# Mixture output steps of batches 0 and 1 among the causal attention tiles of batches 2 and 3

**Trace summary.** The page is one execution under the profiler, slowest core; times in us unless marked ns, Lnnn a source line. Parts: engine busy times, 40 slices in busy tenths (PEclk is TensorE's granted clock), DMA queues, the critical chain, the costliest instruction groups (busy, mean ns, idle before and its releaser), DMA issues.

```text
span 544.3 us, 7002 instructions
## 1 busy us (share of the span) xinstructions
PE 463.2 (85%) x2368; PEld 366.5 (67%) x2368; DVE 326.2 (60%) x825; ACT 242.7 (45%) x507; POOL 240.7 (44%) x196
## 2 busy tenths in 40 slices
PE   2776699999999889843998966979998989789797
PEld 1666488888778467732786645957786579646596
DVE  5667766644754476766343847774774700589943
ACT  1454555667676457411335331024543358234441
POOL 2396756778778424121686574133430000234420
PEclk9578789999999989955899995978995899989989
DMA  8500000000000370000000000020000000000001
GB/s 354 209 1 0 0 2 1 2 0 2 0 2 0 131 335 1 0 2 0 0 2 1 1 1 0 1 107 1 1 0 2 0 1 1 0 1 0 2 0 40
DMA packets 2195, 16.39 MB, mean 30 GB/s; under 512 B 368, under 2 KB 1008, under 8 KB 1264
## 3 DMA queue, kind: packets, MB, share of 16 engines
q1 hardware_dynamic: 2160, 15.94, 7.3%
HBM read 15.42 MB, written 0.52 MB: 29 GB/s over the span
## 4 chain that ended last, share of the span: by engine, by line
PE 49%; DVE 19%; POOL 18%; issue 9%; ACT 3%; DMA 1%; POOLq 0%; DVEq 0%; ACTq 0%
POOL rounded_scores L408 10%; POOL rounded_probsT L408 5%; PE banks L728 5%; PE banks L765 4%; PE banks L735 3%; PE banks L866 3%; PE banks L867 3%; PE banks L868 3%; PE banks L915 3%; DVE ln_h L1415 2%; DVE smax L1636 2%; DVE ln_stats L1399 2%; PE banks L1009 2%; PE banks L1061 2%; PE banks L958 2%
## 5 line engine op out<-in xcount | busy, mean ns | idle before, releaser
L361 POOL TENSOR_TENSOR ln_rstd<-ln_var_eps,half_neg 128x2 f32<-128x2 f32 x32 | 22.6, 706 | 145.7 <-DVE ln_var_eps L1404 145.6
L1586 DVE TENSOR_TENSOR scores<-region,banks 128x512 f32<-128x512 f32 x64 | 43.8, 687 | 49.0 <-POOL rounded_scores L408 23.5
L408 POOL TENSOR_TENSOR rounded_scores<-scores,rounded_probsT 128x512 fp32r<-128x512 f32 x43 | 55.9, 1300 | 17.5 <-ACT rounded_probsT L1282 17.5
L1275 ACT ACTIVATE region<-banks 128x512 f32<-128x512 f32 x68 | 40.6, 598 | 39.5 <-PE banks L659 36.5
L1209 ACT ACTIVATE scores<-scores 128x512 f32<-128x512 f32 x48 | 30.3, 631 | 53.5 <-DVE scores L1637 30.5
L735 PEld LDWEIGHTS banks<-in_first,scores 128*128 128x128 f32 x192 | 25.3, 152 | 35.1 <-issue 17.7
L1282 ACT CAST rounded_probsT<-scores 128x512 fp32r<-128x512 f32 x64 | 39.2, 613 | 6.0 <-DVE scores L1586 6.0
L1433 DVE SCALAR_TENSOR_TENSOR in_first<-banks,tanh_gain,in_first 128x256 f32<-128x256 f32 x32 | 15.2, 475 | 41.6 <-PE banks L986 30.7
L735 PE MATMUL banks<-in_first,scores 128*128 128x128 f32 x192 | 32.1, 294 | 9.4 <-ACT scores L1209 5.5
L1303 ACT CAST rounded_probsT<-scores 128x512 fp32r<-128x512 f32 x32 | 19.8, 620 | 43.0 <-PE banks L868 26.1
L1738 DVE TENSOR_TENSOR scores<-banks,hT 128x512 f32<-128x512 f32 x32 | 21.7, 689 | 23.6 <-POOL rounded_scores L427 12.4
(11 more groups left out here) (291 smaller groups left out, 1245.0 us busy)
## 6 DMA issues: line engine op xcount, KB each, us to landing
in_moe0a<-p_moe0a SPq DMA_DIRECT2D x1, 2176.0 KB, 12.0
in_moe0b<-p_moe0b SPq DMA_DIRECT2D x1, 2176.0 KB, 16.7
w_high<-p_mixw SPq DMA_DIRECT2D x1, 2080.0 KB, 8.1
in_moe0a<-p_moe2a SPq DMA_DIRECT2D x1, 2048.0 KB, 12.6
in_moe0b<-p_moe2b SPq DMA_DIRECT2D x1, 2048.0 KB, 17.6
w_high<-p_gqa SPq DMA_DIRECT2D x1, 1408.0 KB, 5.6
in_first<-p_first SPq DMA_DIRECT2D x1, 1228.0 KB, 5.4
in_attn<-p_attn SPq DMA_DIRECT2D x1, 993.0 KB, 7.3
```

The source lines that it names most:

```text
L408: tt(Hlo[i % 3], mid[:, i % 2, :], Hhi[i % 3].bitcast(F32), ALU.subtract).then_inc(sig["h_lo"], 1)
L1275: A(H1[:, i % 2, :], PS[:, 6 + i % 2, :], ACT.Gelu_apprx_tanh).then_inc(sig["h1"], 1)
L1586: tt(Hg[:, i % 2, :], H1[:, i % 2, :], PS[:, 4 + i % 2, :], ALU.mult).then_inc(sig["hg"], 1)
```

**Timings so far.**

- median of 3 runs: 541.29 us (541.24 to 541.32)
- profiled execution: 546.06 us, span 544.3 us
- TensorE busy: 463.2 us, 85%
- VectorE busy: 326.2 us, 60%
- ScalarE busy: 242.7 us, 45%
- GpSimd busy: 240.7 us, 44%
- chain that ended last: TensorE 49%, VectorE 19%, GpSimd 18%, issue 9%
- residual additions (L1433, VectorE, x32): 475 ns each
- VectorE, 320 to 337 us: busy 12.7 of 17 us
- TensorE, 320 to 337 us: busy 8.1 of 17 us
- TensorE, 337 to 355 us: busy 17.6 of 18 us

**Reference program.**

```python
rw = gating(h)                                      # [4, 256, 16]
q = einsum('bte,bted->btd', rw, einsum('btc,ecd->bted', h, q_proj))   # k, v likewise
scores = where(causal, einsum('bqd,bkd->bqk', q, k) / sqrt(64), -inf)
attn = einsum('bqk,bkd->bqd', softmax(scores), v)   # [4, 256, 64]
mixed = attn[:, :, None, :] * rw[..., None]         # [4, 256, 16, 64]
y = einsum('bted,edc->btc', mixed, o_proj)          # [4, 256, 128]
x = x + tanh(g_ffn[1]) * y                          # then layernorm and block 4
```

**Change tried.** The mixture's steps become a function `mix_step` on TensorE and on VectorE. Steps 0 to 7 (batches 0 and 1) are called in pairs behind the parts of tiles 4 to 7, and steps 8 to 15 with the two that drain them behind the tail as before. The scores of the tail move from banks 4 and 5 to 3 and 7, the transposed probabilities are all in bank 6, and the attention of batches 2 and 3 goes to bank 2, which batches 0 and 1 use before it; waits on the copies that free a bank go with this. The first gate broadcasts wait for the last projection unit, not for the tail's last scores, and VectorE now waits for its copy of batch 1's attention ahead of the tail. No arithmetic changes.

```diff
--- before.py
+++ after.py
@@ -264,7 +264,8 @@
 
 
         EARLY3, ATT3 = NT // 2, E1 + 6
-        SBANK3, TBANK3 = [1, 0, 1, 0, 4, 5, 4, 5], [6, 6, 6, 6, 6, 7, 6, 7]
+        TAIL3 = 4
+        SBANK3, TBANK3 = [1, 0, 1, 0, 3, 7, 3, 7], 6
         LBANK = 7
         GATES5 = 8
         POS1 = OPEN1 + 9
@@ -307,7 +308,7 @@
 
         def abank3(b):
 
-            return (2, slice(b * T, (b + 1) * T)) if b < 2 else (b, slice(0, T))
+            return 2, slice(b % 2 * T, (b % 2 + 1) * T)
 
         def tile3(i, turn):
 
@@ -792,24 +793,14 @@
                     pe.wait_ge(sig["v3_set"], 1)
                 if t >= 2:
                     pe.wait_ge(sig["s3_sub"], t - 1)
-                if t == EARLY3:
-
-                    pe.wait_ge(sig["xe_set"], UNITS3)
                 mm(bank(SBANK3[t])[:, 0:keys], qT3[0:D1, b, j * P:(j + 1) * P], kT3[0:D1, b, 0:keys],
                    start=True, stop=True).then_inc(sig["s3_mm"], 1)
 
             def probs_transpose3(t):
                 pe.wait_ge(sig["s3_norm"], t + 1)
-                if t <= EARLY3:
-
-                    pe.wait_ge(sig["vT_set"], 1) if t == 0 else pe.wait_ge(sig["PT3_set"], t)
-                elif t == EARLY3 + 1:
-
-                    pe.wait_ge(sig["vT_set"], 2)
-                else:
-                    pe.wait_ge(sig["PT3_set"], t - 1)
+                pe.wait_ge(sig["vT_set"], 1) if t == 0 else pe.wait_ge(sig["PT3_set"], t)
                 for k in range(t % 2 + 1):
-                    m = tr(bank(TBANK3[t])[:, k * P:(k + 1) * P], S3[:, t % 4, k * P:(k + 1) * P], ident)
+                    m = tr(bank(TBANK3)[:, k * P:(k + 1) * P], S3[:, t % 4, k * P:(k + 1) * P], ident)
                 m.then_inc(sig["PT3_mm"], 1)
 
             def attend3(t):
@@ -818,10 +809,7 @@
                 pe.wait_ge(sig["v3_set"], b // 2 + 1)
                 if j == 0:
 
-                    if b in (0, 3):
-                        pe.wait_ge(sig["qk_set"], 1 if b == 0 else 2)
-                    else:
-                        pe.wait_ge(sig["a3_set"], b)
+                    pe.wait_ge(sig["qk_set"], 1) if b == 0 else pe.wait_ge(sig["a3_set"], b)
                 k2, cols = abank3(b)
                 for k in range(j + 1):
                     m = mm(bank(k2)[:, cols][:, j * P:(j + 1) * P], v3d[:, b, k, :],
@@ -884,39 +872,48 @@
                         probs_transpose3(i - 2)
                     if EARLY3 <= i - 3:
                         attend3(i - 3)
+                    if i < EARLY3 + TAIL3:
+                        mix_step(2 * (i - EARLY3))
+                        mix_step(2 * (i - EARLY3) + 1)
+                for i in range(2 * TAIL3, B * E1 // 4 + 2):
+                    mix_step(i)
+
+            def mix_step(i):
+
                 n = E1 // 4
-                for i in range(B * n + 2):
-                    b = due(i, 11)
-                    if b is not None:
-                        ln_T(4, b)
-                    b = due(i, 13)
-                    if b is not None:
-                        queries(4, b)
-                    if i < B * n:
-                        b, k = divmod(i, n)
-                        pe.wait_ge(sig["s3_sub"], NT) if i < 2 else pe.wait_ge(sig["mix_set"], i - 1)
-                        for q in range(2):
-                            p = 2 * k + q
-                            m = mm(bank(4 + i % 2)[:, q * T:(q + 1) * T], pair16[:, p * P:(p + 1) * P],
-                                   gT3[:, b * T:(b + 1) * T], start=True, stop=True)
-                        m.then_inc(sig["bp_mm"], 1)
-                    if 2 <= i < B * n + 2:
-                        v = i - 2
-                        b, k = divmod(v, n)
-                        pe.wait_ge(sig["mix_set"], v + 1)
-                        if k == 0:
-                            if b < 2:
-                                side_free(3, b)
-
+                b = due(i, 11)
+                if b is not None:
+                    ln_T(4, b)
+                b = due(i, 13)
+                if b is not None:
+                    queries(4, b)
+                if i < B * n:
+                    b, k = divmod(i, n)
+                    pe.wait_ge(sig["xe_set"], UNITS3) if i < 2 else pe.wait_ge(sig["mix_set"], i - 1)
+                    for q in range(2):
+                        p = 2 * k + q
+                        m = mm(bank(4 + i % 2)[:, q * T:(q + 1) * T], pair16[:, p * P:(p + 1) * P],
+                               gT3[:, b * T:(b + 1) * T], start=True, stop=True)
+                    m.then_inc(sig["bp_mm"], 1)
+                if 2 <= i < B * n + 2:
+                    v = i - 2
+                    b, k = divmod(v, n)
+                    pe.wait_ge(sig["mix_set"], v + 1)
+                    if k == 0:
+                        if b < 2:
+                            side_free(3, b)
+
+                            pe.wait_ge(sig["v3_set"], 2)
+                        else:
                             pe.wait_ge(sig["a3_set"], B)
-                        for q in range(2):
-                            p = 2 * k + q
-                            for j in range(2):
-                                m = mm(bank(b)[:, j * C:(j + 1) * C],
-                                       mixT[:, v % 4, q * T + j * P:q * T + (j + 1) * P],
-                                       w("o3")[:, p * C:(p + 1) * C], start=(p == 0 and j == 0),
-                                       stop=(p == E1 // 2 - 1), skip_group_check=True)
-                        m.then_inc(sig["mix_used"], 1)
+                    for q in range(2):
+                        p = 2 * k + q
+                        for j in range(2):
+                            m = mm(bank(b)[:, j * C:(j + 1) * C],
+                                   mixT[:, v % 4, q * T + j * P:q * T + (j + 1) * P],
+                                   w("o3")[:, p * C:(p + 1) * C], start=(p == 0 and j == 0),
+                                   stop=(p == E1 // 2 - 1), skip_group_check=True)
+                    m.then_inc(sig["mix_used"], 1)
 
             def experts5():
                 pe.wait_ge(load["moe2"], 16)
@@ -1172,7 +1169,7 @@
 
                 if t >= 2:
                     act.wait_ge(sig["a3_mm"], t - 1)
-                copy(PT3[:, t % 2, 0:ks], PS[:, TBANK3[t], 0:ks]).then_inc(sig["PT3_set"], 1)
+                copy(PT3[:, t % 2, 0:ks], PS[:, TBANK3, 0:ks]).then_inc(sig["PT3_set"], 1)
 
             def units(s):
                 lag = LAG[s]
@@ -1744,30 +1741,38 @@
                     if i == UNITS3 - 1:
                         outputs3(0)
                 outputs3(1)
+                dve.wait_ge(sig["a3_set"], 2)
                 for i in range(EARLY3, NT + 1):
                     if i < NT:
                         masked3(i)
                     if EARLY3 <= i - 1:
                         normalise3(i - 1)
+                    if i < EARLY3 + TAIL3:
+                        mix_step(2 * (i - EARLY3))
+                        mix_step(2 * (i - EARLY3) + 1)
                 for b in (2, 3):
                     outputs3(b)
                 dve.wait_ge(sig["a3_set"], B)
+                for i in range(2 * TAIL3, B * E1 // 4):
+                    mix_step(i)
+
+            def mix_step(i):
+
                 n = E1 // 4
-                for i in range(B * n):
-                    if i < B * n:
-                        b = i // n
-                        dve.wait_ge(sig["bp_mm"], i + 1)
-                        if i >= 4:
-                            dve.wait_ge(sig["mix_used"], i - 3)
-                        ab = aT3[:, b, :].unsqueeze(1).broadcast_to([P, 2, T])
-                        tt(heads(mixT[:, i % 4, :], T), heads(PS[:, 4 + i % 2, :], T), ab, ALU.mult)\
-                            .then_inc(sig["mix_set"], 1)
-                    b = due(i, n + 3)
-                    if b is not None:
-                        residual(3, b, ready=("mix_used", (b + 1) * n))
-                    b = due(i, n + 5)
-                    if b is not None:
-                        ln_norm(4, b)
+                if i < B * n:
+                    b = i // n
+                    dve.wait_ge(sig["bp_mm"], i + 1)
+                    if i >= 4:
+                        dve.wait_ge(sig["mix_used"], i - 3)
+                    ab = aT3[:, b, :].unsqueeze(1).broadcast_to([P, 2, T])
+                    tt(heads(mixT[:, i % 4, :], T), heads(PS[:, 4 + i % 2, :], T), ab, ALU.mult)\
+                        .then_inc(sig["mix_set"], 1)
+                b = due(i, n + 3)
+                if b is not None:
+                    residual(3, b, ready=("mix_used", (b + 1) * n))
+                b = due(i, n + 5)
+                if b is not None:
+                    ln_norm(4, b)
 
             def router5():
                 dve.wait_ge(sig["r5_mm"], 1)
```

**After the run.** Run time went down by 0.77%.

The changed kernel takes 538.15 us as the median of 17 executions (532.61 to 542.26), the kernel before 541.83 us (17 executions in the same rounds). The ratio is 0.9923, with a 95% interval of 0.9899 to 0.9948: faster by 0.8%, 3.7 us by the medians. The forecast was 537.2 us, with a range of 534.8 to 540.0.

What follows compares the result with a forecast made beforehand. VectorE, partly held by GpSimd, was taken to pace the causal tail and TensorE the mixture steps behind it. Saving 6.8 us less 2.7 us of longer tail gave 4.1 us off 541.3: 537.2 us, range 534.8 to 540.0.

Steps and rivals of the forecast that it cites:

- TensorE's saving behind the tail: Mixture steps behind the causal tail: TensorE does steps 0 to 5 earlier, so six pitches of 1.13 us, 6.8 us, leave.
- VectorE's cost in the tail: Causal tail: eight multiplies, 5.6 us, and batch 0's residual, about 1.4 us, end it only 2 to 3 us later.
- GpSimd's hold on VectorE: Causal tail: VectorE's tensor-scalar operations end when a GpSimd operation ends; tile 5's normalisation took 3.18 us, tile 7's 0.35 us.
- the holds being filled: Causal tail: multiplies reading banks run while GpSimd works, filling time tensor-scalar operations spend waiting; otherwise the tail ends 7 us later.
- TensorE's clock: Last transposes of the tail: TensorE, kept busier, should hold a higher clock than 0.50.
- The slower side: Tail grows over 8 us if GpSimd holds up multiplies or TensorE keeps half clock; about 543 us, slower chance 0.08.

**Why the prediction was right, and which terms were off.**

The main cause of the gain is the placement: six of TensorE's sixteen output products, with seven of its gate broadcasts, left a stretch in which TensorE had next to no free time (busy 19.47 of 19.90 us) and went into one in which it was idle for over half the time (busy 7.54 of 15.83 us). The stage, from the first masked score of tile 4 to the next block's first score product, fell from 35.73 to 31.38 us, 4.35 us, and the kernel from 541.83 to 538.15 us, ratio 0.9923. With the same banks and waits but all steps behind the tail it took 542.81 us, with a stage of 35.77 us: nothing was left of the gain. A profile of each kernel alone would have told 13.5 us; 9 us of that lie in unchanged work. In what follows the tail is the first part of the stage, up to VectorE's first multiply behind the last attention copy, and the late steps are the rest, up to the next block's first score product.

Point by point:

- **TensorE's saving behind the tail.** Six pitches (a pitch is one gate broadcast and one output product, 1.13 us), 6.8 us, were forecast; 7.56 us were measured. The pitch is the same in both traces (0.24 + 0.89 us). What was missed is the start: before, the first output products waited for a multiply and began 1.26 us behind it (338.42 against 337.16 us), and now those of step 6 lie ready and begin 0.10 us ahead of the first late multiply (337.17 against 337.27 us), 1.36 us sooner. Against that, this first group ran at TensorE's lower clock and took 1.43 us instead of 0.89 us, 0.54 us. 6 x (0.24 + 0.89) + 1.36 - 0.54 is 7.6 us.
- **VectorE's cost in the tail.** 7.0 us of added work were forecast (eight multiplies of 0.70 us and 1.4 us for the residual), and 2.7 us of it as seen at the tail's end. The added work is 6.2 us by start to start (four pairs of multiplies of 1.20 us and 1.39 us for the residual and its statistics), and the tail is 3.21 us longer. So 3.0 us were hidden and not 4.3. That the residual is paid in full is shown by doing it one multiply later, behind the tail: the tail fell by 2.02 us, the 1.39 us of the residual and 0.6 us that TensorE's higher clock saved at the tail's end.
- **GpSimd's hold on VectorE.** The reading was right. A tensor-scalar operation of VectorE that starts while a GpSimd operation runs ends 0.09 to 0.15 us behind it (3.18 us beside GpSimd's 3.13 us scaling, 0.35 us with GpSimd idle). With GpSimd's work moved out of the tail, the kernel before has a tail of 9.77 us instead of 15.83 us. The multiplies, which read a bank, are not held: a pair takes 1.28 us both beside GpSimd's 3.13 us scaling and with GpSimd idle. The Trainium skill, in "SBUF — State Buffer", section "SBUF: two separate sides", says that VectorE and GpSimd share a port pair which an operation takes for its whole length, and names VectorE's two-port modes and operations with two SBUF inputs (these only against a GpSimd operation that reads SBUF) as those that need it. The trace agrees as far as the multiply goes, for it has one input in SBUF and one in a bank and took 1.28 us for a pair in both places. In the changed kernel the eight tensor-scalar operations of the tail add up to 6.86 us instead of 8.99 us, 2.1 us less. The chain of waits does not name GpSimd for such a hold: in the kernel before, the 3.18 us operation is this pair of rows.

```profile
328.16 0.03 DVE region L1717
328.20 3.07 issue
```

- **How much of the gain that is.** Here the prediction leaned too far. It derived the small cost in the tail mostly from the holds being filled. With GpSimd idle in the tail of both kernels, placing the steps there still saves 3.42 us (29.69 to 26.27 us), so the holds add 0.93 us to the gain by these traces, and some 2.2 us by an estimate for equal clocks (the changed kernel took 4.12 us from the last normalisation to the end of the first late output products, the same kernel with GpSimd idle 2.80 us). Even with nothing to fill, the tail grows by 4.85 us and not by 6.2 us, mainly because TensorE does the last transposes and attention products at full clock: from the end of the last normalisation to the first late multiply it is 2.16 us with clock 1.00, against 3.30 us with clock 0.53 when all steps come behind the tail.
- **TensorE's clock.** The forecast that it would rise in the tail holds: 0.84 over the tail, 0.59 before. Where it was to help, from the last transposes on, it was 0.55 against 0.50. TensorE had been idle for 2.15 us just before, while VectorE did the residual; where it had been idle for 0.74 us (the residual moved) and for 1.43 us (GpSimd idle in the tail), the clock there was 1.00. That the idle time is the cause was not tested by itself. The hand-off from the last normalisation to the first late multiply came down from 3.30 to 2.79 us, and the first late products lost those 0.5 us again.
- **The sum.** -6.8 + 2.7 = -4.1 us was forecast for -7.56 + 3.21 = -4.35 us in the stage. Two terms were too small by 0.8 and 0.5 us, on opposite sides, so that the sum came out closer (0.25 us) than its terms, which is luck. The slower side, on which VectorE's multiplies would be held up too, did not come.

**What to carry to other kernels.**

Where one stage is bound by one engine and the stage ahead of it by another, and both are in program order, work of the first engine moved ahead is worth its full pitch per step, and costs what the second engine's share of it adds there; count both, and look for steps whose inputs lie ready at the boundary. Put operations that read a bank beside GpSimd's work and tensor-scalar operations where GpSimd is idle, and keep work that nothing waits for, like a residual, out of the stretch in which that engine is the chain: here that alone was 1.8 us of the stage, though the total did not show it (538.84 against 538.15 us). Ask too whether the work that holds the engine can go elsewhere: moving GpSimd's casts and key blocks out of the tail took 6.04 us off the stage of the kernel before and left a total of 537.89 us, with no step of the mixture moved. Cut the stage out of both traces: here unchanged work made a difference of 9 us between the spans, twice what the change does.

**What the runs showed of the hardware.**

- Moving 13 us of GpSimd's work out of the tail took 6.06 us off a tail of 15.83 us in the kernel before and 4.42 us off one of 19.04 us in the changed one. The key blocks then held a layer norm instead, 3.03 us for 0.59 us, until they were split around it.
- Unchanged work differs between the two traces by more than the stage does. These are the second 10 us of the next block, from 10.00 us behind its first score product, first in the kernel before, then in the changed one. TensorE is busy throughout in both, and gets through 50 matmuls at clock 0.76 and 66 at 1.00:

```profile
367.06:377.06 10.00, 10.00 (x50) 7.57 (x49) 3.88 (x7) 3.87 (x9) 2.95 (x3) 0.76 0.01 2
```

```profile
359.61:369.61 10.00, 10.00 (x66) 7.79 (x66) 6.14 (x12) 5.11 (x12) 4.17 (x4) 1.00 0.01 2
```

  From GpSimd's first to its last score subtraction of that block it was 37.7 us in the first and 34.9 us in the second, 34.4 us with all steps behind the tail, and 36.9 us with the residual late: it does not follow the change. The whole executions of the changed kernel lie between 532.61 us at a mean clock of 0.916 and 542.26 us at 0.899, but one with 0.917 took 537.66 us, so the mean clock alone does not give the time. What decides it was not tried.
